# Conv, top-k attention and expert kernel: the loop turn, the third scores and the last two tiles of the attention are put elsewhere

### What is the reference?

```python
# x: (16, 192, 32, 32); 16 images of 1024 tokens with 192 channels
x = x + conv_mixer(group_norm(x))
t = to_tokens(x)                                  # (16, 1024, 192)

# attention on layernorm(t)
attn_scores = softmax(q @ k.T * scale)            # 1024 x 1024 for each image
gw = softmax(g @ W_gp); gw = gw @ gw.T            # 1024 x 1024 gates
mask = keep_top_values(gw, 0.2)                   # the 204 largest of each row
w = attn_scores * mask
w = w / (w.sum(-1) + 1e-08)
t = t + (w @ v) @ W_proj + b_proj

# expert layer on layernorm(t): 4 experts, the best 2 of each token
y[e] = gelu(h @ w1[e] + b1[e]) @ w2[e] + b2[e]
t = t + (masked[..., e] * y[e]).sum(e)
```

### Which lines change?

- TensorE: the third scores of an image (n = 2) are issued behind the last expert product, not at the start of the attention; the first two images keep the old place. The loop body is rotated, so that the loop turns behind the attention; one image's part moves out of the loop on either side. The transposes of the last tile come before the values product of the last but one, and the tokens of the next image are made one step earlier, behind a wait for the exponentials.
- ScalarE: the second exponentials come between the last two copies of expert rows.
- VectorE: the second maxima come before the exact refinement instead of behind the first mask; the second mask comes at the start of the attention, before the third maxima; the last two tiles are masked together, at n = 5.

```diff
--- before.py
+++ after.py
@@ -915,16 +915,21 @@
                         last = mm(o, WT[:, n % 2, 1, tok], V[:, k, 0:CH], start=False, stop=k == TILES - 1)
                     last.then_inc(s.av_done, 1)
 
-                scores(i, 2)
+                if f is None:
+                    scores(i, 2)
                 pe.wait_ge(s.v_lo_done, 4 * (i + 1))
                 for n in range(TILES):
-                    weights_T(n)
+                    if n < TILES - 1:
+                        weights_T(n)
                     if n == 0 and f is not None:
                         pe.wait_ge(s.y_copied, BLOCKS * (f + 1))
                     if n + 3 < TILES:
                         scores(i, n + 3)
-                    elif following and n >= TILES - 2:
-                        tokens(i + 1, range(2 * (n + 2 - TILES), 2 * (n + 3 - TILES)), 48 * (i + 2))
+                    elif following and n < TILES - 1:
+                        pe.wait_ge(s.e_ready, TILES * i + n + 2)
+                        tokens(i + 1, range(2 * (n + 3 - TILES), 2 * (n + 4 - TILES)), 48 * (i + 2))
+                    if n == TILES - 2:
+                        weights_T(n + 1)
                     weighted_values(n)
 
             tokens(0, range(4), 48)
@@ -959,11 +965,15 @@
             attention(1, None, True)
             of_early = tokens_and_gates(2, 1)
             experts_and_scores(2, of_early)
-            with pe.Fori(2, LAST) as i:
-                attention(i, i - 2, True)
+            attention(2, 0, True)
+            with pe.Fori(2, LAST - 1) as i:
                 outputs(i - 2, range(0, 2))
                 of_early = tokens_and_gates(i + 1, i, i - 2)
                 experts_and_scores(i + 1, of_early)
+                attention(i + 1, i - 1, True)
+            outputs(LAST - 3, range(0, 2))
+            of_early = tokens_and_gates(LAST, LAST - 1, LAST - 3)
+            experts_and_scores(LAST, of_early)
             attention(LAST, LAST - 2, False)
             outputs(LAST - 2, range(0, 2))
             pe.wait_ge(s.t2_ready, TILES * (LAST + 1))
@@ -1246,6 +1256,8 @@
                     act.wait_ge(s.v_lo_done, 4 * (search_image + 1))
                     exps(search_image, 0)
                 copy_rows(f, BLOCKS - 2, follows)
+                if search_image is not None:
+                    exps(search_image, 1)
                 copy_rows(f, BLOCKS - 1, follows)
 
             def outputs(f, halves, bank0=4):
@@ -1278,7 +1290,7 @@
                 if f is None:
                     act.wait_ge(s.v_lo_done, 4 * (i + 1))
                     exps(i, 0)
-                exps(i, 1)
+                    exps(i, 1)
                 for n in range(TILES):
                     high_weights(n)
                     if n + 2 < TILES:
@@ -1993,9 +2005,9 @@
                 dve.drain()
                 search_end()
                 maxima(i, 0)
+                maxima(i, 1)
                 exact_rows(i)
                 masked(i, 0)
-                maxima(i, 1)
 
             def search_end():
 
@@ -2079,17 +2091,24 @@
                     dve.wait_ge(s.t2_ready, TILES * i + n + 1)
                     return v.bn_stats(st2[:, n, :], t2[:, n, :])
 
+                dve.wait_ge(s.w_masked, TILES * i + 1)
+                masked(i, 1)
                 dve.wait_ge(s.proj_added, i + 1)
                 maxima(i, 2)
                 if not (isinstance(i, int) and i == 0):
                     dve.wait_ge(s.t2_saved, 16 * i)
                 for n in range(TILES):
-                    if n >= 1:
+                    if 1 <= n < TILES - 1:
                         attended(n - 1)
                     low_weights(n)
-                    if n + 1 < TILES:
+                    if n == TILES - 1:
+                        attended(n - 1)
+                    if 1 <= n < TILES - 2:
                         dve.wait_ge(s.w_masked, TILES * i + n + 1)
                         masked(i, n + 1)
+                    if n == TILES - 3:
+                        dve.wait_ge(s.w_masked, TILES * i + n + 2)
+                        masked(i, n + 2)
                     if n + 3 < TILES:
                         maxima(i, n + 3)
                 second_variance(0)
```

### What did one profiled run look like?

How to read it: one execution, slowest core, us unless ns; L and a number is a source line. 1 busy time by engine, 2 the same in 40 slices (tenths; PEclk the granted TensorE clock), 3 DMA queues, 4 the chain that set the end, 5 groups by cost and what they waited for, 6 DMA issues and landing times.

```text
span 3285.2 us, 70249 instructions
## 1 busy us (share of the span) xinstructions
PE 2553.0 (78%) x21920; PEld 2020.0 (61%) x21920; DVE 2413.7 (73%) x5814; ACT 1810.0 (55%) x3547; POOL 1709.9 (52%) x1946
## 2 busy tenths in 40 slices
PE   1551828878889797888788898878888888889786
PEld 1430515757667575767567676757676666767676
DVE  5558887787778787788777787878777777878312
ACT  4232425638484655647384756647483847466454
POOL 0010212656656565666657565666666575656562
PEclk9665868989999898989899898989998998989888
DMA  9102202233151423232241414242322414132332
GB/s 225 34 21 97 67 18 69 66 73 76 41 114 38 99 63 81 68 82 68 59 95 44 99 53 90 66 80 68 88 66 64 92 44 102 50 85 62 74 97 76
DMA packets 358250, 242.58 MB, mean 74 GB/s; under 512 B 276641, under 2 KB 329665, under 8 KB 356674
## 3 DMA queue, kind: packets, MB, share of 16 engines
q1 hardware_dynamic: 322496, 171.45, 22.6%
q0 software_dynamic: 24576, 58.75, 5.7%
q10 hardware_dynamic: 10754, 7.00, 0.9%
HBM read 70.78 MB, written 103.42 MB: 53 GB/s over the span
## 4 chain that ended last, share of the span: by engine, by line
POOL 35%; issue 25%; PE 24%; DVE 5%; ACT 3%; POOLq 2%; DMA 2%; DVEq 2%; ACTq 1%; SPq 0%
POOL h_lo L1356 9%; POOL xs_dram L1379 6%; POOL y L1408 4%; POOL h L1398 3%; POOL rows L1398 3%; PE PS L706 3%; PE PS L705 3%; PE PS L707 3%; PE PS L666 2%; POOL rows L1405 2%; PE PS L667 2%; PE PS L668 2%; PE PS L670 2%; PE PS L669 2%; POOL h L1405 2%
## 5 line engine op out<-in xcount | busy, mean ns | idle before, releaser
L1356 POOL TENSOR_TENSOR h_lo<-h,h_hi 128x512 f16<-128x512 f32 x495 | 626.8, 1277 | 454.3 <-ACT h_hi L1212 446.6
L1221 ACT ACTIVATE h<-PS,b_block 128x256 f32<-128x256 f32 x990 | 418.1, 482 | 256.4 <-PE PS L670 244.8
L1954 DVE TENSOR_SCALAR_CACHE_REDUCE scr<-gw,PS 128x1024 f16<-128x1024 f32 x384 | 492.2, 1282 | 76.9 <-ACT gw L1188 42.2
L706 PE MATMUL PS<-W2hl,h_hi 128*128 x2112 | 539.1, 255 | 0.0
L705 PE MATMUL PS<-W2hl,h_hi 128*128 x2112 | 538.4, 255 | 0.1
L707 PE MATMUL PS<-W2hl,h_lo 128*128 x2112 | 537.4, 254 | 0.0
L1276 ACT CAST WT<-PS 128x512 f16<-128x512 f32 x256 | 138.0, 588 | 380.4 <-PE PS L901 380.4
L1212 ACT CAST h_hi<-h 128x512 f16<-128x512 f32 x528 | 316.0, 644 | 0.0
L1204 ACT ACTIVATE scr<-gw,nthr 128x1024 f16<-128x1024 f32 x256 | 295.8, 1155 | 20.8 <-DVE nthr L1963 14.6
L913 PE MATMUL PS<-V,WT 128*128 128x192 f16 x1024 | 255.3, 249 | 41.0 <-issue 35.8
L1379 POOL DMA_INDIRECT xs_dram<-rows,table x256 | 253.3, 989 | 50.6 <-issue 50.5
(11 more groups left out here) (428 smaller groups left out, 7266.3 us busy)
## 6 DMA issues: line engine op xcount, KB each, us to landing
ys_dram<-y_rows SPq DMA_DIRECT2D x176, 192.0 KB, 2.3
res_dram<-t SPq DMA_DIRECT2D x15, 768.0 KB, 6.0
y<-res_dram SPq DMA_DIRECT2D x14, 768.0 KB, 8.7
x_main<-x SPq DMA_DIRECT2D x16, 512.0 KB, 3.9
out<-o_main SPq DMA_DIRECT2D x15, 512.0 KB, 2.9
gw<-x SPq DMA_DIRECT2D x8, 768.0 KB, 7.5
xs_dram<-rows SPq DMA_DIRECT2D x5, 1024.0 KB, 8.9
rem<-x SPq DMA_DIRECT2D x16, 256.0 KB, 4.2
```

What stands on the lines that cost most here:

```text
L706: mm(o, h_hi[:, b % 2, j // 2, tok], w_lo, start=False, stop=False)
L1221: last = a(h32[:, p % 4, m], PS[:, up_bank(p, early), m], ACT.Gelu, bias=biases[:, b, j:j + 1], scale=1.0 / (S_X * S_W))
L1356: g.tensor_tensor(h_lo[:, b % 2, c, :], h32[:, p % 4, :], h_hi[:, b % 2, c, :], ALU.subtract).then_inc(s.h_lo_done, 1)
L1954: settled(v.tensor_scalar(junk[0], gw[:, n, :], thr[:, n:n + 1], None, ALU.is_ge, ALU.add, accum_out=cnt[:, n:n + 1]))
```

### What were the times without the change?

| | |
|---|---|
| median time, and range of 3 | 3286.6 us (3286.58 to 3287.41) |
| the profiled execution | 3287.39 us, span 3285.2 us |
| TensorE (PE) busy | 2553.0 us, 78% |
| VectorE (DVE) busy | 2413.7 us, 73% |
| ScalarE (ACT) busy | 1810.0 us, 55% |
| GpSimd (POOL) busy | 1709.9 us, 52% |
| mean granted TensorE clock | 0.893 |
| chain that ended last | POOL 35%, issue 25%, PE 24%, DVE 5%, ACT 3% |

### What happened to the run time?

Change in run time: -0.72%.

The change makes the kernel 0.7% faster: 3264.0 us (median of 6, 3261.79 to 3275.18) against 3288.39 us (median of 6, 3286.58 to 3292.78) in the same comparison; the ratio is 0.9928, with a 95% interval of 0.9918 to 0.9938.

A forecast was written before the change was run, and what follows sets the result against it. In ordinary images GpSimd's run and its reciprocal root end last, so 0 us there; four other images gain 4 x 3 = 12 us, less some 2 us for TensorE's turn: 3286.6 - 10 = 3277 us, between 3267 and 3289.

The forecast's parts named there:

- Ordinary images gain nothing: In 12 images by the trace, the gain turns into a longer VectorE wait for GpSimd's reciprocal root: 0 us.
- The first half: After the attention in ordinary images, the gain becomes a longer VectorE wait for GpSimd's root, 48.5 us in all before.
- the change starts GpSimd's run no earlier, so 0 us: GpSimd's run starts when the last expert rows are stored; the change starts it no earlier, so ordinary images gain 0 us.
- Strongest way to the other side: VectorE's denser start meets GpSimd's gathers, lengthening the run 1.2 us in 12 images: 14 us against 10, 3291 us; slower: 0.11.
- the sign: Meeting VectorE's denser start was to make GpSimd's run in 12 images longer, by 1.2 us each.
- Four images that GpSimd doesn't limit: The first two images and the two with an exactly refined tile gain 3 us each, 4 x 3 = 12 us.
- The mean: The gain of 3 us taken for each of the four images without GpSimd's limit.
- the turn's price: Some 2 us lost because TensorE's turn now stands before its outputs.
- The waits at the end of that attention: In a refined-tile image, the new order of the last two tiles is worth up to 2.33 + 0.64 us.
- the sum: Ordinary images 0 us, four other images 12 us, less some 2 us for TensorE's turn: 10 us.

The follow-up runs named there:

- all eight kernels: Kernel before (ratio 1), after (0.9928), only TensorE's part (1.0016), attention end (0.9958), early second mask (0.9957), after with old attention end (0.9964), one-input masks before (0.9808), after (0.9789).

### Why was the prediction wrong?

**The main cause of the measured 24 us** is that GpSimd's run, its gathering, weighting and adding of the expert rows, became shorter. This run ends last in an ordinary image (one of the 11 in the loop where VectorE refines no tile); from the first gather to the last sum it took 42.58 us before and 41.39 us after, in the mean. With image 15 that is 14.1 us of the 25.4 us between the two profiled spans. It became shorter because VectorE's masks, which read two SBUF tensors, hold up GpSimd's gathers, products and sums, and the change moves one mask per image ahead of the first gather and shifts the others. With masks that read one SBUF tensor and take the same 1.27 us, put into both kernels, the run took 38.00 us in the one and 37.92 us in the other: the difference is gone, and the kernel before dropped by 63 us (3290.4 to 3227.4 us). What GpSimd's 48 operations of a run took beyond their undisturbed durations ("held time") was 4.88 us in the kernel before and 3.75 us after; the rest of the run is 37.6 to 37.7 us in all eight kernels.

**The second cause** is the new end of the attention, where the last two tiles are masked together and TensorE transposes the last tile earlier. Taken out of the full change, it left the kernel at 3276.1 us, 12 us above the full change's 3264.0 us, with GpSimd's run as short (41.42 against 41.39 us). It gains where GpSimd's run does not set the end: 8.4 us in the first three images and the second one with a refined tile, and 3.0 us from image 15 on, by one profiled execution of each.

The Trainium skill, page "SBUF — State Buffer", sections "Who interferes with whom" and "Summary: rules for kernel authors", has this rule: a VectorE operation with two SBUF inputs and a GpSimd operation that reads SBUF contend, and the second one to issue is blocked until the first finishes. The runs here agree: GpSimd was held beside masks with two SBUF inputs (4.88 us a run) and not beside masks with one (0.40 us a run, no operation by over 0.25 us).

Point by point:

- *Ordinary images gain nothing: the sooner end of VectorE's attention becomes a longer wait for GpSimd's root.* The first half was right. The wait went from 48.5 to 63.7 us, the first gather did not start sooner (89.86 us into an image before, 90.15 us after), and moving TensorE's loop turn and third scores alone, which freed the 2.56 us that TensorE stood idle ahead of those scores and nearly all of the 39.2 us that VectorE waited for maxima, brought nothing (3293.5 against 3290.4 us). **The step that failed** is "the change starts GpSimd's run no earlier, so 0 us": it took the run's length as given. The run measured 1.19 us less per ordinary image, and with 0.41 us behind the root and 0.29 us lost ahead of the run the image is 1.31 us shorter; times 11 that is 14.4 us.
- *Strongest way to the other side: VectorE's denser start meets GpSimd's gathers and lengthens the run by 1.2 us.* The mechanism was the one that decided; the sign was wrong. That the size came out at 1.2 us is luck, as it was worked out from no row. The denser start lies ahead of the first gather: in one image the two first masks end at 1015.5 and 1016.9 us, and the gathers begin at 1017.3 us. What becomes denser there is missing later. The sign can't be had from "denser"; it needs the masks counted in the run, seven before and six after, and the places where they meet GpSimd's operations. With seven masks the held time was 4.83 to 5.47 us, with six 3.75 to 4.33 us. The case where it does go the other way exists: TensorE's part alone moves VectorE's work without taking a mask out, and lengthened the run by 0.55 us.
- *Four images that GpSimd doesn't limit gain 3 us each, 12 us, less 2 us for TensorE's turn ahead of its outputs: 10 us.* The first three gained 1.0, 2.0 and 4.0 us, and the second one with a refined tile lost 1.7 us: 5.3 us together. The mean was too high, and the turn's price was too low in that last image. With only TensorE's turn and third scores moved, TensorE stood 3.93 us before its outputs there, VectorE waited 3.04 us for it behind the root, and the image took 2.9 us longer. With the early second mask added it took 3.0 us longer, and with the new end as well 1.7 us.

  In the same image of the kernel after, VectorE and GpSimd collide once more:

```profile
1576.61 4.48 DVE L2069 SCALAR_TENSOR_TENSOR E<-gw,kth,E 128x1024 f32<-128x1024 f32 x1
...
1575.77 0.95 POOL L1410 DMA_INDIRECT h<-ys_dram,table_next  x1 [0.30 <-issue]
1576.73 4.73 POOL L1417 TENSOR_TENSOR rows<-rows,gates_next 128x192 f32<-128x192 f32 x8
```

  A mask that comes level with GpSimd's eight products takes 4.48 us instead of 1.28 us. That this costs the image time is not shown: with the early second mask alone a mask there took 4.55 us, and the image was 0.6 us shorter than in the kernel before. The waits at the end of that attention, 2.33 and 0.64 us for TensorE, did shrink, but VectorE then waited 1.63 us for ScalarE, and GpSimd waited 6.31 us for VectorE instead of 3.40 us:

```profile
1607.66 1.29 DVE L2077 TENSOR_TENSOR WT<-PS,WT 128x512 f16<-128x512 f32 x2 [1.63 <-ACT WT L1288]
...
1610.99 1.05 POOL L1363 TENSOR_TENSOR rstd<-rstd,half_exp 128x4 f32<-128x4 f32 x1 [6.31 <-DVE rstd L1728]
```

- *The rest of the sum.* Image 15 and all that follows it is 5.0 us shorter, which the sum had at 0: 1.7 us before the first gather, 1.0 us in the run, 2.2 us behind the root.
- *The 0.41 us behind the root*, which the sum had at 0 too, are a matter of TensorE's granted clock. The stretch from VectorE's use of GpSimd's reciprocal root to the next search for the gates' thresholds was measured in the 88 ordinary images of all eight kernels. It takes 41.9 to 42.1 us where the clock has come back from half (1.2 GHz) to its full level (2.4 GHz), and stays there for the next 15 us, less than 17.0 us behind that use (28 images). It takes 42.8 to 43.3 us where that comes over 18.2 us behind it (41 images); 19 images lie between in both. Of the 11 ordinary images one was of the short kind before the change and five after it, and four more images that are about 1 us shorter make some 0.4 us in the mean of 11. Two images of the kernel after, each from 16.9 to 18.6 us behind the use of the root (stretch, its length, TensorE's busy time and matmuls, granted clock, then DMA), show 16 matmuls at full clock and 7 at half, though TensorE had been busy for 4.29 of the 4.90 us before in both:

```profile
1260.73:1262.43 1.70, 1.70 (x16) 1.00 1.33 364
...
1439.55:1441.25 1.70, 1.70 (x7) 0.50 1.78 166
```

What stays open: why the clock comes back sooner in some images, and how the new end of the attention gains in each image that GpSimd's run doesn't limit. Put into the kernel before by itself it gained 13 us (3275.2 against 3288.7 us), but in its one profiled execution these gains are spread otherwise: image 1 is 2.5 us longer there, and the ordinary images are 4.3 us shorter.

### What carries over to other kernels?

When one engine's chain ends last, its length isn't a constant: look at the spread of its own instructions' durations (0.94 to 1.91 us for equal gathers here) and at what the neighbour ran beside the long ones, before a change on the neighbour is written off as hidden. Beside GpSimd work that sets the end, count the VectorE instructions with two SBUF tensors that fall into its run, and move them out of it, or give them one SBUF input where the computation allows it. Here moving one mask per image early took 15 us off the time by itself, of which the run's shortening explains some 7 us. Masks with one input took 63 us off, but they leave a product out, so that is what the collision costs and not a gain to be had. Filling 2.56 us of idle TensorE per image was worth nothing.

### What did the runs show of the hardware?

- A VectorE instruction of 1.28 us with two SBUF tensors holds up a gather that GpSimd issues by software as well as GpSimd's arithmetic: gathers of 0.95 us took 1.29 us when started 0.80 us into a mask and 1.87 us when started 0.23 us into it. In the kernel before, GpSimd's run sets the end in 12 images; all 38 gathers held in them ended 0.81 to 0.82 us behind the mask. A VectorE instruction of the same size, type and duration with one SBUF tensor held none of 218 operations that it met.
- The loser can be either side. With products of 0.50 us back to back, GpSimd held a mask over seven of them (4.48 us). The mask is recorded as starting 0.12 us before the first product, while the gather ahead of it was still running; the eighth product then took 1.48 us.
- The same collision stands in the search: GpSimd's low parts of 128x512 took 1.62 us in the mean where they met VectorE's selection below the threshold (L1971, which reads the gates twice from SBUF), in 122 cases of the kernel before, and 1.16 us beside the counts (L1954, one SBUF input), in 213 cases. No run here changed that.
